# Two graph convolutions by sorted visits: sixteen places for visits, adds twelve one-hots behind, constants in groups of four tiles

**Profiler page.** How to read it: one execution, slowest core, us unless ns; L and a number is a source line. 1 busy time by engine, 2 the same in 40 slices (tenths; PEclk the granted TensorE clock), 3 DMA queues, 4 the chain that set the end, 5 groups by cost and what they waited for, 6 DMA issues and landing times.

```text
span 7160.4 us, 133702 instructions
## 1 busy us (share of the span) xinstructions
PE 5293.3 (74%) x27034; PEld 4367.5 (61%) x27035; DVE 4291.4 (60%) x14137; ACT 2098.6 (29%) x6145; POOL 4564.8 (64%) x4732
## 2 busy tenths in 40 slices
PE   6858788888888888869959999999899999200000
PEld 5634455755755665759959988888888888200000
DVE  8988899799799889765565555555555555100000
ACT  7947666466466566411100000000000011000000
POOL 0000477757757757755766777777777777677777
PEclk9989999799799899755555555555555555555555
DMA  0001111101101101111111111111111111111111
GB/s 16 0 20 39 26 24 25 27 18 25 26 18 25 26 18 25 26 24 33 40 27 24 26 26 26 26 26 26 26 26 26 30 39 39 43 52 52 52 56 51
DMA packets 184467, 210.84 MB, mean 29 GB/s; under 512 B 81357, under 2 KB 100183, under 8 KB 184337
## 3 DMA queue, kind: packets, MB, share of 16 engines
q0 software_dynamic: 151040, 154.97, 9.5%
q1 hardware_dynamic: 15280, 35.45, 1.3%
q10 hardware_dynamic: 18016, 19.05, 0.9%
HBM read 163.62 MB, written 45.54 MB: 29 GB/s over the span
## 4 chain that ended last, share of the span: by engine, by line
PE 55%; DVE 15%; issue 14%; POOL 12%; DVEq 3%; DMA 1%; ACT 0%; SPq 0%; POOLq 0%; ACTq 0%
PE ps L648 44%; POOL acc L395 11%; PE ps L553 9%; DVE late L1005 3%; DVE place_i L983 3%; DVE acc L1026 2%; DVE hi_onehot L817 2%; DVE late L1016 1%; POOL scratch L362 1%; DVE picked L977 1%; PE ps L700 1%; DVEq L1024 1%; DVE prt_onehot L817 1%; DVE acc L873 1%; DMA scratch<-table,source 0%
## 5 line engine op out<-in xcount | busy, mean ns | idle before, releaser
L362 POOL DMA_INDIRECT scratch<-table,source x3920 | 3805.7, 971 | 2317.5 <-issue 1098.9
L648 PEld LDWEIGHTS ps<-scratch,late 128*128 128x128 f32 x19520 | 3799.1, 285 | 814.0 <-issue 658.0
L648 PE MATMUL ps<-scratch,late 128*128 x19520 | 3971.1, 374 | 368.9 <-DVE late L1016 201.6
L1026 DVE TENSOR_TENSOR acc<-acc,ps 128x128 f32 x4880 | 1367.4, 280 | 1455.2 <-PE ps L648 1432.6
L1016 DVE TENSOR_SCALAR late<-ramp,target 128x256 f32<-128x256 f16 x4392 | 1613.5, 367 | 156.2 <-PE ps L648 87.0
L448 ACT ACTIVATE late<-prt_onehot,scratch 125x128 f16<-125x128 f16 x4000 | 1214.8, 387 | 487.8 <-DVE prt_onehot L817 397.7
L553 PE MATMUL ps<-late 125*128 125x488 f16 x4000 | 1126.5, 372 | 173.8 <-DVE late L1005 170.6
L395 POOL DMA_INDIRECT acc<-lookup,ask_i x800 | 756.6, 946 | 268.8 <-issue 243.6
L525 ACT ACTIVATE acc<-acc,dinv (+1 forms) x196 | 57.5, 340 | 2465.6 <-DVE acc L1026 2465.6
L1005 DVE TENSOR_SCALAR late<-ramp,tcol 125x488 f16<-125x488 f16 x2000 | 692.0, 353 | 0.1
L553 PEld LDWEIGHTS ps<-late 125*128 125x128 f16 x4000 | 360.6, 113 | 328.2 <-DVE late L1005 209.3
(11 more groups left out here) (144 smaller groups left out, 1080.7 us busy)
## 6 DMA issues: line engine op xcount, KB each, us to landing
scratch<-table,source POOLq DMA_INDIRECT x3920, 2.4
out<-acc SPq DMA_DIRECT2D x40, 640.0 KB, 3.0
acc<-lookup,ask_i POOLq DMA_INDIRECT x800, 2.3
table<-acc SPq DMA_DIRECT2D x49, 128.0 KB, 2.5
table<-acc ACTq DMA_DIRECT2D x49, 128.0 KB
lookup<-acc ACTq DMA_DIRECT2D x49, 128.0 KB
late<-embT ACTq DMA_DIRECT2D x47, 128.0 KB, 2.7
scratch<-edge_index SPq DMA_DIRECT2D x2, 976.6 KB
```

The lines of the kernel that those rows point to most:

```text
L362: pool.indirect_dma_start(out=place, out_offset=None, in_=table[r], in_offset=bass.IndirectOffsetOnAxis(ap=source[:, t:t + 1], axis=0)).th ...
L648: last = pe.matmul(visit_ps[k][:, n * FEAT:(n + 1) * FEAT], target_onehot[:, k, n * P:(n + 1) * P], row, start=True, stop=True)
L1026: dve.tensor_tensor(dst, dst, visit_ps[k].rearrange("p (n f) -> p n f", f=FEAT), ALU.add).then_inc(visits_added, 1)
```

**Timings so far.**

| | before |
|---|---|
| median of three runs | 7160.4 us |
| profiled execution, own time | 7162.13 us |
| profiled execution, span | 7160.4 us |
| TensorE busy | 5293.3 us (74%) |
| VectorE busy | 4291.4 us (60%) |
| GpSimd busy | 4564.8 us (64%) |
| ScalarE busy | 2098.6 us (29%) |
| granted clock, 1200 to 3000 us | 0.90 to 0.93 of full speed |
| granted clock from 3000 us on | 0.50 of full speed |

**Reference program.**

```python
def gcn_conv(x, W, b, row, col, num_nodes):
    h = x @ W
    loop = jnp.arange(num_nodes, dtype=row.dtype)
    row_sl = jnp.concatenate([row, loop]); col_sl = jnp.concatenate([col, loop])
    deg = jax.ops.segment_sum(jnp.ones_like(col_sl, dtype=h.dtype), col_sl, num_segments=num_nodes)
    dinv = jax.lax.rsqrt(jnp.maximum(deg, 1.0))
    norm = dinv[row_sl] * dinv[col_sl]
    out = jax.ops.segment_sum(h[row_sl] * norm[:, None], col_sl, num_segments=num_nodes)
    return out + b
h1 = gcn_conv(emb, W1, b1, row, col, 25000)      # emb [25000, 64], W1 [64, 128]
lookup = gcn_conv(h1, W2, b2, row, col, 25000)   # W2 [128, 64]
return lookup[input]                             # input [512, 200], rows of 64 floats
```

**Patch.** The places for one-hots and products go from eight to sixteen (two batches, chosen by the parity of the batch), so PSUM banks 4 to 7 are all used for products. The adds of a visit move one batch back: in a batch VectorE makes the one-hots of batch g, the last four adds of g-2 and the first four of g-1. The two loops that add constants are taken apart: four tiles behind each of 49 visit batches that run alone. To free bank 7, the small matmuls that turn a sorted chunk into source tables use banks 2 and 3, and so the next chunk's sort batches resume two visit batches later. Some buffers move to make room in SBUF; the list of asked rows is loaded late.

```diff
-RING = W8
+ADD_CREDIT = 2 * W8
+RING = 2 * W8
+BEHIND = W8 + len(LATE_ADDS)
+TURN = 2
-        tiles_ps = ps[:, 7, 0:GT]
-        turned_ps = ps[0:CV // VP, 7, :]
+        tiles_ps = ps[:, 2, 0:GT]
+        turned_ps = ps[0:CV // VP, 3, :]
...
             def scale_block(r, n, by, step):
                 act.wait_ge(visits_added, end)
+                act.wait_ge(constant_added, n * BT + (r * NT + BT))
...
-                    pe.wait_ge(decode_step, c * DEC)
+                    pe.wait_ge(sources_ready, c + 1)
                 for k in range(2):
                     clear(place_ps[k])
...
                 turn_sources(c + 1)
-                if c + 2 < CHUNKS:
-                    open_chunk(c + 2)
                 for b in range(at, VB):
-                    if c + 2 < CHUNKS and b < CB:
-                        both(s + b, g + b)
+                    if c + 2 < CHUNKS and b == at + TURN:
+                        open_chunk(c + 2)
+                    if c + 2 < CHUNKS and at + TURN <= b < CB + TURN:
+                        both(s + b - TURN, g + b, (g + b) % 2)
                     else:
-                        plain_batch(0, g + b)
+                        plain_batch(0, g + b, (g + b) % 2)
...
-            def add_constant(r, row, added):
-                dve.wait_ge(visits_added, added + CREDIT)
-                with dve.Fori(0, NB) as n:
-                    for k in range(BT):
-                        tile = acc[:, bass.ds(n * BT + k, 1), :].rearrange("p a f -> p (a f)")
-                        dve.scalar_tensor_tensor(tile, row[:, :], deg[:, bass.ds(n * BT + k, 1)], tile, ALU.mult,
-                                                 ALU.add).then_inc(constant_added, 1)
-                dve.wait_ge(constant_added, (r + 1) * NT)
+            def constant_tiles(r, row, n, done):
+                dve.wait_ge(visits_added, done)
+                for k in range(ET):
+                    tile = acc[:, bass.ds(n * ET + k, 1), :].rearrange("p a f -> p (a f)")
+                    dve.scalar_tensor_tensor(tile, row[:, :], deg[:, bass.ds(n * ET + k, 1)], tile, ALU.mult,
+                                             ALU.add).then_inc(constant_added, 1)
+                dve.wait_ge(constant_added, n * ET + (r * NT + ET))
...
-                dve.wait_ge(visits_added, g * W8 + (k + CREDIT))
+                dve.wait_ge(visits_added, g * W8 + (k + ADD_CREDIT))
                 blk = dve.snap(block_of[k], min_val=0, max_val=NB - 1)
                 dst = acc[:, bass.ds(blk * BT, BT), :]
-                dve.tensor_tensor(dst, dst, visit_ps[k].rearrange("p (n f) -> p n f", f=FEAT),
+                dve.tensor_tensor(dst, dst, visit_ps[odd * W8 + k].rearrange("p (n f) -> p n f", f=FEAT),
                                   ALU.add).then_inc(visits_added, 1)
-            def visit_batch(r, g, late=True, alone=True):
+            def visit_batch(r, g, odd, late=True, add=True, alone=True):
                 for k in range(W8):
-                    target_onehot_of(r, g, k, alone)
+                    target_onehot_of(r, g, k, odd, alone)
                     if k < len(LATE_ADDS):
                         if late:
-                            add_visit(g - 1, LATE_ADDS[k])
-                    else:
+                            add_visit(g - 2, LATE_ADDS[k], odd)
+                    elif add:
                         if k == len(LATE_ADDS):
-                            load_blocks(r, g)
-                        add_visit(g, k - len(LATE_ADDS))
+                            load_blocks(r, g - 1)
+                        add_visit(g - 1, k - len(LATE_ADDS), 1 - odd)
...
-            add_constant(0, c_rep, (CHUNKS - 1) * VB * W8 - len(LATE_ADDS))
-            with dve.Fori((CHUNKS - 1) * VB, BATCHES) as g:
-                visit_batch(0, g)
-            for k in LATE_ADDS:
-                add_visit(BATCHES - 1, k)
+            def constant_batches(r, row, g):
+                first = g * W8 + (W8 - BEHIND + ADD_CREDIT)
+                with dve.Fori(0, GROUPS // 2) as i:
+                    for b in range(2):
+                        visit_batch(r, i * 2 + (g + b), (g + b) % 2)
+                        constant_tiles(r, row, i * 2 + b, i * (2 * W8) + (first + b * W8))
+                visit_batch(r, g + GROUPS - 1, (g + GROUPS - 1) % 2)
+                constant_tiles(r, row, GROUPS - 1, first + (GROUPS - 1) * W8)
+            constant_batches(0, c_rep, ALONE)
+            plain_batches(0, ALONE + GROUPS, VB - GROUPS)
+            last_adds(0, BATCHES - 1, (BATCHES - 1) % 2)
...
             dve.wait_ge(second_written, 16 * GROUPS)
-            add_constant(1, b2_rep, BATCHES * W8)
-            visit_batch(1, BATCHES, late=False)
-            with dve.Fori(BATCHES + 1, 2 * BATCHES) as g:
-                visit_batch(1, g)
-            for k in LATE_ADDS:
-                add_visit(2 * BATCHES - 1, k)
+            for b in range(2):
+                visit_batch(1, BATCHES + b, (BATCHES + b) % 2, late=False, add=b > 0)
+            constant_batches(1, b2_rep, BATCHES + 2)
+            plain_batches(1, BATCHES + 2 + GROUPS, BATCHES - 2 - GROUPS)
+            last_adds(1, 2 * BATCHES - 1, (2 * BATCHES - 1) % 2)
```

More of the change, by code:

```diff
@@ L64 @@
 HROW = LOW + 1 + W8
+HISTW = W8 * (HROW + 1)
 BY_SIGN = 3
@@ L69 @@
 NOWHERE = 600.0
-assert NT % ET == 0 and CV <= RW and CB * W8 * CHUNKS == EC and CB < VB and NB == HIGH and BN == LOW
+assert NT % ET == 0 and CV <= RW and CB * W8 * CHUNKS == EC and CB + TURN < VB and GROUPS % 2 and (VB - GROUPS) % 2 == 0 and CHUNKS * VB % 2 and NB == HIGH and BN == LOW
 assert OUT_GROUPS * OUT_GROUP == OUT_TILES and OUT_SLOTS * OUT_GROUP <= NT
@@ L74 @@
 assert all(t * RECIPROCAL >> 18 == t // RINGT for t in range(CHUNKS * GT)) and CHUNKS * GT * RECIPROCAL < 1 << 23
-assert RINGT <= P and CHUNKS * GB * P < 1 << 15
+assert 3 * EC <= HISTW + CHUNKS * SLOTS <= RINGT * FEAT - SLOTS and RINGT <= P and CHUNKS * GB * P < 1 << 15
 assert CB % 2 == 0 and GROUPS == CB - 1 and LOOPED * STEPS + 4 == CB - 2
@@ L112, in build @@
         ramp = sb("ramp", [P, RW], F16)
-        zeros_f = sb("zeros_f", [P, SLOTS], F32)
-        zeros = zeros_f[:, 0:256].bitcast(F16)
+        zeros_f = scratch[:, HISTW + CHUNKS * SLOTS:HISTW + (CHUNKS + 1) * SLOTS].bitcast(F32)
+        zeros = sb("zeros", [P, 512], F16)
         ones = sb("ones", [P, P], F16)
@@ L183, in build @@
         ramp_i = target[:, 0:RW].bitcast(I32)
-        ask_i = sb("ask_i", [P, OUT_TILES], I32)
+        ask_i = scratch[:, RINGW:RINGW + OUT_TILES]
         spare_row = sb("spare_row", [P, 1], F32)
@@ L333, in _ @@
             count_landings(0)
+            sp.wait_ge(pieces_ready, PIECE_CREDIT + CHUNKS * CB * 2 * W8)
+            sp.dma_start(ask_i, r_input.rearrange("(p t) -> p t", p=P)).then_inc(ask_loaded, 16)
             count_landings(1)
@@ L349, in _ @@
             pool.memset(zeros_f[:, :], 0.0).then_inc(ints_made, 1)
+            pool.memset(zeros[:, :], 0.0).then_inc(ints_made, 1)
             pool.memset(ones[:, :], 1.0).then_inc(ints_made, 1)
@@ L352, in _ @@
             pool.iota(visit_no_i[:, :], pattern=[[1, VP]], base=0, channel_multiplier=VP).then_inc(ints_made, 1)
-            pool.wait_ge(ints_made, 6)
+            pool.wait_ge(ints_made, 7)
             pool.affine_select(out=before[:, :], in_=ones[:, :], compare_op=ALU.is_gt, fill=0.0,
@@ L404, in twice @@
                                 digits[0:EP, :].unsqueeze(2).broadcast_to([EP, EC, 2]))
-            act.wait_ge(ints_made, 6)
+            act.wait_ge(ints_made, 7)
             act.copy(ramp[:, :], ramp_i[:, :]).then_inc(ramps_cast, 1)
@@ L449, in scale_column, with act_onehot @@
                                    scale=digit[k][0:EP, bass.ds(s * W8 + j, 1)]).then_inc(pieces_ready, 1)
-            def act_onehot(g, k):
+            def act_onehot(g, k, odd):
                 n = g * len(ON_ACT) + ON_ACT.index(k)
@@ L458, in act_onehot @@
                 act.wait_ge(visits_multiplied, g * W8 + (k + 1 + VISIT_CREDIT - RING))
-                act.activation(target_onehot[:, k, :], distance[:, 0:BN], ACT.Relu, bias=one_col[:, 0:1],
+                act.activation(target_onehot[:, odd * W8 + k, :], distance[:, 0:BN], ACT.Relu, bias=one_col[:, 0:1],
                                scale=-1.0).then_inc(act_onehots, 1)
@@ L479, in _, with columns @@
                 sort_batch(*divmod(s, STEPS), s + 2 < GROUPS)
-            def columns(s, b, between=None):
+            def columns(s, b, between=None, odd=0):
                 act.wait_ge(rank_step, s * RANK + RANK)
@@ L484, in columns, with visit_batch, both @@
                     if j == 3 and between is not None:
-                        act_onehot(between, ON_ACT[1])
-            def visit_batch(g):
+                        act_onehot(between, ON_ACT[1], odd)
+            def visit_batch(g, odd):
                 for h in range(2):
[L490 to L494, removed]
+                    act_onehot(g, ON_ACT[h], odd)
+            def both(s, b, g, odd):
```

(140 more changed lines are left out.)

2 lines of the change are left out of this document (removed).

**Outcome.** The kernel now needs 2.3% less time.

The change took the kernel from 7159.9 us (median of 8 runs, 7157.99 to 7162.47) to 6999.6 us (median of 8 runs, 6979.90 to 7008.46): 160 us off, a ratio of 0.9773 with a 95% interval of 0.9763 to 0.9784. The profiled execution of the changed kernel took 6973.1 us (span 6971.3 us), which is the lower end of its runs; of before, 7162.1 us (span 7160.4 us). The two profiles are thus 189 us apart, 29 us more than the medians.

A forecast was written before the change was run, and what follows sets the result against it. Limits: TensorE in chunk 4, GpSimd in the second pass, VectorE and TensorE in turn in the mixed stretch. 60 + 25 + 75 = 160 us off gives 7000 us, range 6910 to 7085.

The forecast's parts named there:

- Chunk 4, forecast 60 us off: Visits of chunk 4, alone: TensorE is the limit at half clock; constants spread behind batches take 60 us off.
- The step that the constants no longer stop TensorE ahead of chunk 4: Ahead of chunk 4: the first constant loop idles TensorE about 66 us; spread constants fall into VectorE's idle time.
- wider rings change nothing for a TensorE that is already full: Visits of chunk 4: TensorE, busy 48.8 of 50 us at half clock, gains nothing from wider rings.
- Second pass, forecast 25 us off: Second pass: 25 us off, from GpSimd's waits behind the second constant loop, not that loop's whole length.
- The step that GpSimd sets it: Second pass: GpSimd is the limit at 1.26 us per gather; 1960 gathers need about 2470 us whatever TensorE does.
- all 28.2 us of GpSimd's waits for visits: Second pass: these waits were said to come from the second constant loop, behind which TensorE starts late.
- Mixed stretch, forecast 75 us off: Mixed stretch: VectorE and TensorE release each other; about 155 us of add waits go, half taken as gain, 75 us.
- 128 us of add waits in 1800 us: Mixed stretch: VectorE waits 128.1 us for visits just multiplied; adds one batch later should find them done.
- That the waits for rank sums stay: Mixed stretch: the wait for rank sums, 45.0 us, was to stay unchanged.
- The strongest way to the slow side: TensorE's clock falls to 0.50 in a quarter of mixed sort batches: about 200 us more, ending near 7200 us.

**Why the prediction was right, and where only the sum was.**

The forecast was 7000 us and the measured median 6999.6 us, but the three terms of the sum, 60, 25 and 75 us, did not all hold.

The main cause of the measured gain is that the adds stand twelve one-hots behind instead of four to five. With the adds put back in their old order and all else of the change kept, the kernel took 7074.9 us, 75 us more: about half of the gain of 160 us. By the profiles the loss lies in chunk 4 (43 us) and in the mixed stretch (57 us against one profile of the whole change, 41 against another). The spread constants are the second cause: with the two loops back and all else kept, the kernel took 7038.9 us, 39 more, and chunk 4 took 617.6 instead of 559.3 us. The two parts overlap, so their shares do not simply add up.

Chunk 4, forecast 60 us off, measured 92. The forecast took TensorE to be the limit, full at 48.8 of 50 us, and the gain to be the end of one stop. The step that the constants no longer stop TensorE ahead of chunk 4 held: the loop put back cost 58 us there. The step that failed is "wider rings change nothing for a TensorE that is already full". "Busy 48.8 of 50 us" was 213 matmuls, 235 ns each; with the change the same engine at the same half clock did 236 in 50 us, 212 ns each. In the old order VectorE stands, by the program, at an add until half of the batch has been multiplied, and only then makes the one-hots that TensorE needs next; with that order put back in the changed kernel the count was 213 again. The profile had counted most of this loss as busy time; the column of weight loads beside it (46.35 of 50 us, 50.00 after) showed more of it. The faster pace gave a further 34 us, until GpSimd's gathers became the limit: 424 gathers from 2904 to 3440 us are 1.26 us each, almost without a pause. The two parts also need each other: the constants spread in the old kernel alone took only 41 us off chunk 4, as they lengthened each batch from 7.5 to 8.0 us.

Second pass, forecast 25 us off, measured 23. The step that GpSimd sets it, at 1.26 us per gather, held: 238 gathers in 300 us before, 239 after, though TensorE could do 20% more matmuls in that time (1408 in 300 us with every second gather left out, against 1179). With half the gathers, the second pass fell from 2476 to 1992 us, up to its last gather. The size of the term, though, was near by luck. The forecast put all 28.2 us of GpSimd's waits for visits down to the second constant loop. They are 51 waits: one of 13.0 us, when TensorE was late behind the loop, and fifty of 0.30 us, the gap that GpSimd shows between any two gathers, and after the change there are still 58 of these, 17.7 us. With the constants spread in the old kernel the long wait was gone. So the loop explains about 13 of the 23 us. The other 10 go with gathers that lasted 952 ns on the mean before and 946 after; why is open. With the loops put back beside sixteen places the second pass was only 5 us longer.

Mixed stretch, forecast 75 us off, measured 68 in one profile and 52 in another. The number was near and the mechanism was not. The prediction read 128 us of add waits in 1800 us as a loss of every batch, and took half of what it scaled up from them, a share for which it had no row. That the waits for rank sums stay did not hold: over the same 1600 us they rose from 39.1 to 70.2 us (48.2 with the adds in their old order). In the steady part of a chunk the adds had waited 0.5 us in 300, and the pace is the same before and after (1656 and 1639 matmuls in 300 us). The waits sat in the turns between chunks (42.9 us in the 220 us of one), where visits run alone and the clock falls to 0.50, 1.2 GHz. There, in the same 20 us of the run, TensorE did 143 matmuls with the clock still up, where before it was down and did 88; and at half clock it does 96 against 88, so that sorting, in which the clock is up, resumes sooner. The visit batches that run alone in a turn also no longer stand in one row of eleven but as two and nine, and there are sixteen places; with these alone (the adds in their old order) the stretch was 11 us shorter than before. How the remaining 57 us divide between the pace and the longer stay at full clock was not taken apart.

The sum came out to the microsecond by compensation, which is luck. The profiled run was 189 us faster than that of before; the median run is 29 us slower than the profiled one. A second profile of the unaltered kernel, 20 us slower than the first, has 16 of these in the mixed stretch. The median run's mixed gain is thus an estimated 68 - 27 = 41 us if all of the difference between the spans, 6997.9 - 6971.3 = 27 us, lies there. That it does is not shown. Then what was measured is about 92, 23 and 41 us, with 6 us at the two ends: the forecast of 60 was too small in chunk 4, and that of 75 too large in the mixed stretch.

The strongest way to the slow side, a clock that falls in more of the mixed batches, did not come: the granted clock is 0.96 from 1200 to 1800 us and 0.95 from 1800 to 2400 us, where it was 0.93 and 0.92.

**What to carry to other kernels.**

Read the pace of a stretch by counts (instructions in a window) before its busy share: an engine at 98% had 10% in hand, and the count at the same clock, or the weight-load column, tells. Before a wait total is scaled to a whole stretch, cut the stretch where the work changes: here nearly all of the waits lay in the turns, and almost none in the steady part that the scaling was meant for. And where a spread loop moves into another loop, the slack for it must be there in that loop's order: the same constants were free behind adds that stand twelve one-hots back, and cost 0.5 us a batch behind adds that stand four back.

**What the runs showed of the hardware.**

With every second gather of the second pass left out, TensorE was busy 300.00 of 300 us with float32 visits, and its granted clock stayed at 0.50 all the same; in the kernel before, while sort batches were mixed in, it was at 1.00 with 259.89 of 300 us busy. The Trainium skill (TensorE: Matmul & The Clock Gate, Part 1) says that the clock has two levels and follows how busy the engine has been; the trace agrees on the two levels, but busy time as the profile counts it did not bring the upper one back.

Ten runs of the changed kernel had spans of 6971 to 7007 us, at mean granted clocks of 0.692 down to 0.688. The kernel before, whose mixed stretch also has such turns, stayed within 4.5 us in eight runs.
